# A two-layer graph kernel: bank copies and layer 0 placed by half chunks in the closing part, turns and product of tiles 3 and 4 apart in the loop

### Which function is being tuned?

```python
# x: (8, 2048, 256), adj: (8, 2048, 2048) symmetric 0/1 with a full diagonal
h = maximum(layernorm(x), 0)
# layer 0: the 25 neighbours of lowest number, their elementwise maximum
idx = top_k(where(adj != 0, -arange(2048), -inf), 25)
agg = h[idx].max(over the 25);  if a row has <= 25 neighbours: agg = maximum(agg, 0)
x = x + relu(concat([h, agg]) @ W0 + b0)
# layer 1: attention over all neighbours
h = maximum(layernorm(x), 0)
hidden = h @ W1.T
s = leaky_relu((hidden @ a[0])[:, None] + (hidden @ a[1])[None, :], 0.2) - 1e12 * (adj == 0)
x = x + softmax(s) @ hidden + bias1
```

### What does the change do?

The tables get a third number, the half chunk behind which the work stands, and layer 0 gets two tables (`TURNED_AT` for the turns, `LAYER0_AT` for the product, half a chunk later). PE does the work behind the half chunk named; ACT does its copy one half chunk later (`place` is the half chunk before), behind the exponential and the rising part of that half chunk. In the loop `chunk` becomes `half_chunk`: the turns of tiles 3 and 4 stand between the two half chunks of chunks 3 and 7, the products behind the second; the second pack of index words (`index_prep`) moves from behind chunk 3 into chunk 4. Nothing is computed in another way; the number of instructions of each kind is the same.

```diff
-SCORES_AT = {(0, 2): 1, (1, 4): 2, (2, 1): 3, (3, 1): 4, (3, 3): 5, (3, 5): 6, (4, 1): 7}
-MAXIMA_AT = {(0, 2): 1, (1, 4): 2, (2, 2): 3, (3, 2): 4, (3, 4): 5, (4, 0): 6, (5, 0): 7}
-LAYER0_AT = {(0, 0): 0, (0, 5): 1, (1, 3): 2, (2, 3): 3}
-RESCALED_AT = {(3, 3): 0, (3, 5): 1, (4, 0): 2}
+SCORES_AT = {(0, 2, 1): 1, (1, 4, 0): 2, (2, 1, 1): 3, (3, 1, 1): 4, (3, 3, 1): 5, (3, 5, 0): 6, (4, 1, 0): 7}
+MAXIMA_AT = {(0, 3, 0): 1, (1, 4, 1): 2, (2, 2, 0): 3, (3, 2, 0): 4, (3, 4, 0): 5, (3, 5, 1): 6, (4, 1, 1): 7}
+TURNED_AT = {(0, 0, 1): 0, (0, 5, 0): 1, (1, 3, 0): 2, (2, 2, 1): 3}
+LAYER0_AT = {(0, 1, 0): 0, (0, 5, 1): 1, (1, 3, 1): 2, (2, 3, 0): 3}
+RESCALED_AT = {(3, 3): 0, (3, 5): 1, (4, 1): 2}
...
@@ ACT, closing part
+                            if place in SCORES_AT:
+                                row_scores(a1_rows[SCORES_AT[place] % 3])
+                            if place in MAXIMA_AT:
+                                row_maxima(m_rows[MAXIMA_AT[place] % 3], maxima_read)
+                            if place in TURNED_AT:
+                                cat_copy()
+                            place = (k, c, i)
...
@@ PE, closing part
+                            if (k, c, i) in LAYER0_AT:
+                                layer0_product(LAST, LAYER0_AT[k, c, i])
+                            if (k, c, i) in SCORES_AT:
+                                row_scores(setups + SCORES_AT[k, c, i], diag_last)
+                            if (k, c, i) in MAXIMA_AT:
+                                row_maxima(setups + MAXIMA_AT[k, c, i])
+                            if (k, c, i) in TURNED_AT:
+                                layer0_turned(LAST, TURNED_AT[k, c, i])
...
@@ PE, loop
-                        chunk(a, c)
-                    if c == 3:
-                        gathered(2)
-                    if "index" in stages and c == 3:
+                        half_chunk(a, 2 * c)
+                    if "gather" in stages and c in (3, 7):
+                        layer0_turned(s, 2 + c // 7)
+                    if "index" in stages and c == 4:
                         index_prep(s + 1, 1)
-                    if c == 7:
-                        gathered(3)
+                    if "attend" in stages:
+                        half_chunk(a, 2 * c + 1)
+                    if "gather" in stages and c in (3, 7):
+                        layer0_product(s, 2 + c // 7)
```

More of the change, by code:

```diff
@@ L665, in last_quad @@
                 task_starts(0, 1)
+                place = None
                 for k in range(len(TASKS)):
@@ L674, in last_quad @@
                                 task_starts(k + 1, i)
[L676 to L679, removed]
+                            if place in SCORES_AT:
[5 more added lines that the diff above has]
+                            place = (k, c, i)
                         if (k, c) in RESCALED_AT:
                             rescaling(RESCALED_AT[k, c])
-                        if (k, c) in LAYER0_AT:
-                            cat_copy()
                     if k == BEFORE_LAST:
@@ L1254, in layer0, with layer0_turned @@
             def layer0(s, t):
+                layer0_turned(s, t)
+                layer0_product(s, t)
+            def layer0_turned(s, t):
                 if t == 0:
@@ L1266, in layer0, with layer0_product @@
                 mm.then_inc(b1_full, 1)
+            def layer0_product(s, t):
                 pe.wait_ge(b1_free, b1.n + 1)
@@ L1348, in attend_setup, with half_chunk @@
                     penalty_turned(a, j)
[L1350 to L1357, removed]
+            def half_chunk(a, j):
+                pe.wait_ge(wgt_made, NJ * a + j + 3)
+                if j == 0:
+                    pe.wait_ge(out_made, a + 1)
+                products(a, j, j == 0, j == NJ - 1)
+                if j + 2 < NJ:
+                    penalty_turned(a, j + 2)
             def last_quad():
```

### What did one profiled run look like?

One profiled execution on the slowest core, in us unless ns is written; L12 is line 12 of the kernel. 1 busy time (PEld: TensorE's weight loads), 2 busy tenths in 40 slices (PEclk: granted clock), 3 DMA queues, 4 the chain that ended last, 5 costly groups with the idle time before them and its releaser, 6 DMA issues. The chain is left out here.

```text
span 4272.3 us, 38334 instructions
## 1 busy us (share of the span) xinstructions
PE 2461.5 (58%) x8788; PEld 1511.5 (35%) x8788; DVE 2597.2 (61%) x6757; ACT 1564.7 (37%) x1748; POOL 3071.6 (72%) x3204
## 2 busy tenths in 40 slices
PE   1322345666556566655566665656565556666788
PEld 0111123434333343433333333334343333433455
DVE  5554557565576666666666656666666665665643
ACT  3112233434433333444343443433343433344344
POOL 4777777777777777777777777777777777777710
PEclk6655567778777777777777877777777777777899
DMA  7455567777776777776777777677777767666520
GB/s 287 149 187 173 187 189 219 198 226 214 215 232 207 229 197 217 218 222 214 221 212 216 210 217 232 207 229 197 219 223 214 223 206 223 196 199 190 184 73 35
DMA packets 477228, 866.03 MB, mean 203 GB/s; under 512 B 308298, under 2 KB 309204, under 8 KB 456660
## 3 DMA queue, kind: packets, MB, share of 16 engines
q0 software_dynamic: 153600, 419.64, 35.1%
q1 hardware_dynamic: 305140, 378.64, 28.3%
q10 hardware_dynamic: 18432, 67.12, 4.1%
HBM read 690.98 MB, written 119.54 MB: 190 GB/s over the span
## 5 line engine op out<-in xcount | busy, mean ns | idle before, releaser
L531 POOL DMA_INDIRECT near<-table_dram,idx x3200 | 3071.4, 960 | 1012.6 <-issue 960.3
L1337 PE MATMUL acc<-hid,wgt 128*128 (+1 forms) x4096 | 1057.7, 406 | 78.8 <-ACT wgt L612 74.4
L919 DVE TENSOR_TENSOR highest<-near,highest 128x512 f32<-128x512 f32 x1280 | 889.6, 695 | 43.8
L1337 PEld LDWEIGHTS acc<-hid,wgt 128*128 128x128 f32 x4096 | 818.1, 203 | 220.4 <-issue 67.9
L916 DVE TENSOR_TENSOR highest<-near 128x512 f32<-128x512 f32 x128 | 89.7, 701 | 886.0 <-DMA near<-table_dram,idx 883.9
L576 ACT ACTIVATE nm_t<-adj_i,big_c 128x2048 bf16<-128x2048 int32 x128 | 502.0, 3949 | 6.9 <-DMA adj_i<-in_adj_dram 4.4
L606 ACT ACTIVATE pen<-a_b,a_rise 128x512 f32<-128x512 f32 x448 | 307.5, 690 | 380.6 <-DMA nm_c<-nm_q 362.6
L1270 PE MATMUL bank<-w_sb,h_t 128*128 128x256 f32 x1024 | 355.7, 507 | 150.9 <-ACT h_t L694 150.9
L612 ACT ACTIVATE wgt<-pen,a_slope 128x512 f32<-128x512 f32 x448 | 304.4, 680 | 319.4 <-PE pen L1330 286.2
L694 ACT ACTIVATE h_t<-bank 128x512 f32<-128x512 f32 x128 | 76.0, 594 | 852.8 <-PE bank L1264 852.8
L853 DVE MAX8 top<-key 128x8 f32<-128x256 f32 (+1 forms) x1024 | 351.6, 385 | 6.2 <-DVE x_q L935 0.8
(11 more groups left out here) (151 smaller groups left out, 2336.4 us busy)
## 6 DMA issues: line engine op xcount, KB each, us to landing
adj_i<-in_adj_dram SPq DMA_DIRECT2D x128, 1024.0 KB
nmask_dram<-nm_t ACTq DMA_DIRECT2D x128, 512.0 KB
nm_q<-nmask_dram SPq DMA_DIRECT2D x29, 2048.0 KB, 8.5
near<-table_dram,idx POOLq DMA_INDIRECT x3200
h_q<-table_dram SPq DMA_DIRECT2D x32, 512.0 KB
x_q<-in_x_dram SPq DMA_DIRECT2D x32, 512.0 KB, 5.1
xmid_dram<-x_q SPq DMA_DIRECT2D x32, 512.0 KB, 4.2
o_q<-xmid_dram SPq DMA_DIRECT2D x32, 512.0 KB, 7.6
```

Of the source, the lines that this page charges most:

```text
L531: pool.indirect_dma_start(out=near[:, t % 2, k, :], out_offset=None, in_=table, in_offset=bass.IndirectOffsetOnAxis(ap=idx[:, t, k:k + 1], ...
L919: nc.vector.tensor_tensor(highest[:, :], pair(k), highest[:, :], ALU.max).then_inc(mx_step, 1)
L1337: mm = nc.tensor.matmul(acc[:, t, 0:C + 1], wgt_part(j)[:, t * P:(t + 1) * P], hid[:, bass.ds(batch * NJ + j, 1), 0:C + 1].rearrange("p a ...
```

### How long did it take before?

| | us |
|---|---|
| three runs | 4258.11, 4268.09, 4269.52 |
| median | 4268.09 |
| the profiled execution | 4274.35 |
| span of its instructions (first to last) | 4272.3 |
| busy: POOL, DVE, PE, ACT | 3071.6 (72%), 2597.2 (61%), 2461.5 (58%), 1564.7 (37%) |

### What happened to the run time?

The kernel needs nearly the same time, 0.33% less.

| | before | after |
|---|---|---|
| runs | 6 | 6 |
| median, us | 4263.47 | 4248.53 |
| lowest to highest | 4258.11 to 4269.52 | 4242.25 to 4260.39 |
| the profiled execution | 4274.35 | 4260.39 |

The ratio is 0.9967, 95% interval 0.9953 to 0.9982: 14.9 us less, between 7.7 and 20. The medians of before on two of the later chips (4271.55 and 4273.97) include one execution each that took far longer, 4849 and 6199 us, which the ratios leave out. The time forecast was 4253 and the gain 15; the range 4244 to 4262 holds the median. The profiled execution of after is the slowest of its six.

What follows compares the result with a forecast made beforehand. POOL's gather queue bounds the loop, which gains 0; PE bounds the closing part. Waits of 20.6 us go, new ones leave 12.8, low clock adds 2.4: 15 off the 4268.09 median gives 4253 us, range 4244 to 4262.

Steps and rivals of the forecast that it cites:

- exponential behind copies: Closing part: twelve of PE's product waits for the exponential, one ACT copy each, should go, 15.9 us less.
- layer 0's copy: Closing part: layer 0's product waits for its copy in four places; a half chunk in between should remove 2.7 us.
- scores of task 1: Closing part: PE gets there at 4014.95, the diagonal is done at 4016.9, so a new wait of 2.0 us.
- scores of task 2: Closing part: PE gets there at 4077.2, the diagonal is done at 4080.3, so PE waits 3.1 us.
- scores of task 6: Closing part: DVE needs 16.8 us to this diagonal's end, PE has 16.1 of work, so PE waits 0.9.
- ends of tasks 3 and 4: Closing part: scores that covered DVE's accumulator reads moved ahead, leaving waits of 0.6 and 1.1 to 1.3, together 1.8 us.
- The low clock: Closing part: gain of 1.6 us for the low stretch from 4166.08 and 0.8 for half of one from 4020.30.
- The prediction's alternative: Closing part: new waits at tasks 1 and 2 would each bring a low stretch again, making the sum 14.4 us.
- The last step: Loop's end: PE waits for `agg`, so tile 4's product and the closing part's start come 0 to 2.9 us later.
- rival 1: Codes become the wait: DVE late at tasks 1, 2 and 6, each with a low stretch; 4259 us, chance 0.25.
- rival 2: The copies still wait: the wait for the exponential only moves, only layer 0's 2.7 goes; 4265 us, chance 0.05.
- Rival 3: Loop: a late half chunk delays normalised rows beyond the 5.7 us free and holds POOL; 4293 us, chance 0.06.

Runs made afterwards that it cites:

- loop_only: The loop's new order with the closing part of the kernel before, against the kernel before: 4272.96 us against 4271.19, ratio 1.0004.
- late_3: The changed kernel with tile 4's product in the loop made four times over in place of once: 4260.08 us.

### Why was the prediction right?

**The bound.** POOL's row in after is

```profile
POOL near L532 <- issue: 961.5, 3154, 0.3
```

against 3150 waits of 0.3 at most. The loop gives and takes nothing: `loop_only` 1.0004.

**The waits of the closing part**, term by term, us:

| term | predicted | measured |
|---|---|---|
| exponential behind copies | -15.9 | -16.1 |
| layer 0's copy | -2.7 | -2.7 |
| `m_c` | -1.5 | -1.5 |
| diagonal, old wait | -0.5 | -0.5 |
| scores of task 1 | +2.0 | +1.79 |
| scores of task 2 | +3.1 | +2.97 |
| scores of task 6 | +0.9 | +0.93 |
| ends of tasks 3 and 4 | +1.8 | +1.67 |
| sum | -12.8 | -13.4 |

The measured idle time fell by 13.3. The new waits stand where they were worked out:

```profile
4022.06 2.04 PE L1312 MATMUL bank<-nm_t,ones_f 128*128 128x512 f32 x2 [1.79 <-DVE nm_t L980]
...
4081.23 2.08 PE L1312 MATMUL bank<-nm_t,ones_f 128*128 128x512 f32 x2 [2.97 <-DVE nm_t L980]
4083.10 3.63 PE L1345 MATMUL acc<-hid,wgt 128*128 128x257 f32 x8
...
4176.12 1.12 PE L1312 MATMUL bank<-nm_t,ones_f 128*128 128x512 f32 x2 [0.93 <-DVE nm_t L980]
...
4180.46 1.97 PE L1345 MATMUL acc<-hid,wgt 128*128 128x257 f32 x8 [0.52 <-DVE lin L1027]
...
4192.70 1.97 PE L1345 MATMUL acc<-hid,wgt 128*128 128x257 f32 x8 [1.15 <-DVE x_ln L1043]
```

From task 3's first product to task 7's it is 71.5 us in place of 82.2, 10.7 less; 9 to 11 was forecast.

**The low clock is the step that failed**, though the sum came out near. I counted 1.6 for the stretch at 4167.10 and 0.8 for half of that at 4020.30, as if they were the code's. Neither holds. The first is missing in `loop_only`, whose code is the same there. The second has not got shorter: behind the wait at 4022.06 the scores take 2.04 in place of 1.12, and the clock in that row's stretch was 0.52. The longer wait at task 2 has a longer low stretch than before, where I counted nothing: 4081.23 and 4083.10 above, 2.08 and 3.63. The busy time fell by 5.7 in this pair. Some 3.6 of it is the clock, as three stretches didn't come, two of them in tasks 3 to 7, where PE was busy 108.0 before and 103.8 after. The other 2 or so are a term that the sum put at nothing: a product that needn't wait starts while the matmuls ahead of it still run.

Three executions with the places of before were busy 236.2 in the mean, five with the places of after 232.6 (228.6 to 233.8). A pair can lie anywhere from -0.4 to 10.9, 3.6 in the mean, with the overlap in each of them; that leaves the clock some 1 to 1.5 in the mean. So the forecast of 2.4 above the waits came near by luck, not by its reason: idle time of 13.3 and an overlap of some 2 make 15.3 without any clock, by estimate, where the medians gave 14.9 and 15.2.

The prediction's alternative came from the Trainium skill (TensorE: Matmul & The Clock Gate, "What's actually happening"), by which the throttled clock is the default and activity releases it: the new waits at tasks 1 and 2 each bring a low stretch, 14.4 in all. The trace of after agrees, at both waits; that of `late_3` does not, with the clock at 1.00 behind the same 1.79 and 2.97. The same section of the Trainium skill also says that how many matmuls run at the low clock at a kernel's start varies from run to run. No sentence of the prediction took that up; these runs show a like variation in the middle of a kernel.

**The last step.** A loss of 0 to 2.9 was kept for the range. In after PE waits for `agg` longer, the half chunk behind the turns runs at the low clock (0.58 granted from 3961.73 to 3968.61), and DVE does wait for the product:

```profile
3961.73 0.69 PE L1268 MATMUL bank<-cst,h_q 128*128 128x128 f32 x2 [3.07 <-DVE agg L926]
...
3962.64 3.63 PE L1345 MATMUL acc<-hid,wgt 128*128 128x257 f32 x8
3966.06 2.61 PE L1278 MATMUL bank<-w_sb,h_t 128*128 128x256 f32 x8
```

```profile
3968.92 0.42 DVE L937 SCALAR_TENSOR_TENSOR x_q<-bank,x_q 128x256 f32<-128x256 f32 x1 [0.38 <-PE bank L1280]
```

That is 0.4 in this execution. I wrote that PE runs these rows at full clock now and took 0: it didn't, and the bounds were right to reach to the low one.

**The rivals.** Codes do become the wait in three places, as rival 1 has it, but at the prices already in the sum; its low stretches come in some executions only. The copies don't wait (rival 2). Rival 3 is real at 15.6 us of lateness and only begins at 6.7; the change is at 0.4, in the last step.

### What carries over to other kernels?

When an engine copies a bank out for another, put the copy behind the work that the other engine needs next, not where the bank becomes full: here that order alone made 20.9 us of idle time between two kernels with the same places. Sum idle time and busy time of the bound engine apart: idle is the code's and can be worked out wait by wait, while low clock read from one execution is not a term to count on. A part of the busy time is the code's too, here some 2 us, and is seen where both kernels run at one clock. Work that is moved later, like tile 1's product, carries its consumer's chain with it, and the gain is what is left after that chain's next meeting with the bound engine.

### What did the runs show of the hardware that was not expected?

- With the same closing part and operands, PE's idle time in a stretch of 250 to 270 us came out at 31.82, 31.81 and 31.81 in three executions and at 18.49, 18.48, 18.50 and 18.49 in four others, with 18.81 in a fifth (`late_3`), while its busy time went from 233.4 to 239.5 for the first three. What decides whether a low stretch follows a wait of 1.3 to 3.0 is open; no run was made that steers it.
- The gathers' durations vary as a whole: 3062.9 to 3075.2 us in sum over 3200 gathers in the eleven profiles without extra products, all with the same POOL code, with the gaps between them at 974.5 to 975.4. The loop's length follows, which by itself moves a run by up to 12 us.
